# A graph layer whose blocks of the adjacency matrix stay on the chip: two adds fewer at a row's end, 25 slots, 66 blocks kept

## The chip, the cores and the metric

One core of one Trainium2 chip. The metric is device time in microseconds of one execution; three runs of the kernel before gave 824.78, 825.08 and 827.05.

## The reference

`x` is 8192 x 64 and `adj` 8192 x 8192, in fp32. The layer is

```python
h = jnp.maximum(_layernorm(x, axis=-1), 0.0)
A = adj + I                                   # 1 added on the diagonal
d = jax.lax.rsqrt(A.sum(axis=1))              # from the sum of each row
out = (d[:, None] * A * d[None, :]) @ (h @ W + b)
out = (out - out.mean(axis=0)) * rsqrt(out.var(axis=0) + 1e-5) * gamma + beta
x = x + leaky_relu(out, 0.01)
```

A column j of A is multiplied with row j of `h @ W + b`, scaled by d[j]; so no block of A can be multiplied before the rows that bear its column's number are summed in full.

## The kernel before, in words

The matrix is cut into 16 x 16 blocks of 512 x 512 (1 MiB each). Block (g, c) lies in block row g and block column c. Rows are worked in order. `y[c]` is the scaled right hand side for column c; it exists once row c is summed, scaled by GpSimd (lines 462 and 466).

- Blocks with c < g (`lower`) and the diagonal one are loaded as a tile, summed by VectorE into `racc`, and multiplied by TensorE as soon as y[c] is there.
- Blocks with c > g can't be multiplied yet. The next few of them (`BAND`, made by `kept_blocks`) are loaded as tiles, summed, and kept in their slots until y[c] exists. The others (`far`) are read once for the row sum only, in pieces of up to 1 MiB that ScalarE sums (line 601), and once more at the end (`again`), to be multiplied.
- `HELD` is the most slots that may be taken when a row ends, the closing block included; `SLOTS` is how many there are. The difference circulates there.

SP issues all loads in one fixed order; ahead of each it waits until the slot's former tile has been summed, multiplied or reduced (lines 426 to 434). `make_plan` fixes beforehand, with constants for the durations, which slot each load takes and in which order TensorE multiplies. At a row's end VectorE adds the second to last tile, folds four accumulators into one (lines 649 and 650), and adds the closing tile's four quarters to it (line 657); TensorE turns the sum by a product with ones (`degree`, line 519), VectorE or ScalarE puts the degree down (lines 666, 607), GpSimd raises it to -1/2 and scales y. The closing tile is loaded in two halves (lines 441, 442).

In rows 0 and 1 the layernorm and `h @ W` run beside the sums, in 8 chunks, tied to every third step of the load order (`prologue`); x and its scratch fill three slots until the last chunk is done. The output rows are closed (scaled, with their statistics) as their chains of products end; batch norm and the output come last.

Of the kernel before, what the change touches and what calls it, by code (L numbers as in the profile page):

```python
# [12 lines left out]
SLOTS = 24  # L13
HELD = 19
BANKS = 7
RESTART_BANK = {0: 0, 1: 6}
EVAC_AT = (8, 6)
# [60 lines left out]
def make_steps():  # L78
# [9 lines left out]
    for g in range(G):  # L88
        order = row_order(g)
        blocks = sum(not isinstance(c, tuple) for c in order)  # L90
        nth = 0
        for t, c in enumerate(order):
            if isinstance(c, tuple):
                step = new_step("far", g, None, t)
                fars += 1
                step["load"]["piece"], step["load"]["far"] = c, fars
            else:
                step = new_step("tile", g, c, t)
                nth += 1
                step["block"] = nth  # L100
                if nth == 1:
                    first_of_row = step["load"]
                elif nth == 2:
                    adds += 2
                    step["with"] = first_of_row
                    first_of_row["summed"] = step["load"]["summed"] = adds
                elif nth < blocks:
                    adds += 2
                    step["load"]["summed"] = adds
                else:  # L110
                    adds += RB
                    step["load"]["summed"] = adds
# [9 lines left out]
    for t, gc in enumerate(again):  # L122
# [4 lines left out]
        if t == 0:  # L127
            step["deg"] = G - 1
    return steps


LOAD, TURN, ADD, CLOSE, FOLD, PIECE = 2.49, 2.6, 2.42, 2.95, 2.0, 2.1
PRODUCT, COLD, DEGREE, SCALE = 1.97, 3.5, 1.6, 2.6


def make_plan(steps):
# [7 lines left out]
    waiting, y_at, begun = [], {}, set()  # L144
# [9 lines left out]
    def pe_step(until):  # L154
# [8 lines left out]
        start, u = max(best[0], now["pe"]), best[2]  # L163
        for d in waiting:
# [4 lines left out]
        if u["kind"] == "deg":  # L169
# [26 lines left out]
    reserved = []  # L196
    for step in steps:
        ld = step["load"]
        if step["kind"] in ("again", "xt") and not reserved:
            for _ in range(2):  # L200
                s = min(free_at, key=lambda q: (free_at[q], q))
                reserved.append((s, occupant.get(s)))
                del free_at[s]
# [20 lines left out]
        elif step["kind"] == "tile":  # L224
            if step["block"] > 1:
                while step["g"] >= 1 and step["g"] - 1 not in y_at:
                    assert pe_step(float("inf"))
                now["dve"] = max(now["dve"], ld["land"]) + (CLOSE if step["closes_row"] else ADD)
                if step["block"] == 2:
                    first = step["with"]  # L230
                    first["sum_end"] = now["dve"]
                    if "multiplied" in first:
                        free_at[first["slot"]] = max(first["multiplied"], now["dve"])
            ld["sum_end"] = now["dve"] if step["block"] > 1 else float("inf")
            enqueue_product(ld, False)
            if step.get("folds"):
                now["dve"] += FOLD
            if step["closes_row"]:
                at = now["dve"]
                u = dict(kind="deg", g=step["g"], seq=-1, ready=lambda at=at: at)  # L240
                waiting.append(u)
# [64 lines left out]
def layer_kernel(nc, xn_dram, xt, adj, adjt, consts, out):  # L306
# [3 lines left out]
    products, pe_order, z_slots = make_plan(steps)  # L310
# [3 lines left out]
    row_sum = {s["g"]: s["load"]["summed"] for s in steps if s["closes_row"]}  # L314
# [6 lines left out]
    with ExitStack() as ctx:  # L321
# [8 lines left out]
        racc = sb("racc", [P, RB, TS])  # L330
        zsave = sb("zsave", [P, TS])
        cst = sb("cst", [P, 4 * P + 2])
        ident, swap, w2 = cst[:, 0:P], cst[:, P:2 * P], cst[:, 2 * P:3 * P]
        ones, bias = cst[:, 3 * P:3 * P + F], cst[:, 3 * P + F:4 * P]
        gam, bet = cst[:, 4 * P:4 * P + 1], cst[:, 4 * P + 1:4 * P + 2]
        deg = sb("deg", [P, G, RB])
# [4 lines left out]
        mean, var, rstd = sb("mean", [P, CB]), sb("var", [P, CB]), sb("rstd", [P, CB])  # L341
        stats = sb("stats", [P, 12 * G + 3])
# [3 lines left out]
        rs = racc[:, 2]  # L346
        spread = [racc[:, j] for j in range(2)]
        dcol = [racc[:, 2 + j, 0:HALF] for j in range(2)]
# [4 lines left out]
        h_t = scratch[:, 2]  # L353

        acc = [ctx.enter_context(nc.psum_tensor(f"acc{j}", [P, TS], fp32)) for j in range(BANKS)]
        dps = ctx.enter_context(nc.psum_tensor("dps", [P, TS], fp32))
        m0 = acc[RESTART_BANK[1]]
# [56 lines left out]

        def prologue(n, stage):
# [6 lines left out]
        def _(sp):  # L422
            sp.dma_start(xn, xn_dram).then_inc(x_in, 16)
            for ld in loads:
                before = ld["before"]
                if before is not None:
                    if before["summed"] is not None:
                        sp.wait_ge(summed, before["summed"])
                    if before["far"] is not None:
                        sp.wait_ge(far_done, before["far"])  # L430
                    if before["product"] is not None:
                        sp.wait_ge(used, before["product"]["m"] + 1)
# [18 lines left out]
        def _(pool):  # L451
            nc.gpsimd.memset(power[:], -0.5).then_inc(power_set, 1)
            pool.wait_ge(power_set, 1)
            for step in steps:
                t = prologue(step["n"], 1)
                if t is not None:
                    pool.wait_ge(var_ready, t + 1)
                    nc.gpsimd.tensor_tensor(rstd[:], var[:], power[:], ALU.pow).then_inc(rstd_ready, 1)  # L458
                g = step["deg"]
                if g is not None:  # L460
                    pool.wait_ge(deg_ready, g + 1)
                    nc.gpsimd.tensor_tensor(dinv[:, g], deg[:, g], power[:, 0:RB], ALU.pow).then_inc(dinv_ready, 1)  # L462
# [5 lines left out]
            pool.wait_ge(const_in, 16)  # L468
# [11 lines left out]
        def _(pe):  # L480
            def product(u):
# [3 lines left out]
                if ld["split"] is not None:  # L485
                    wait_rest(pe, ld)
# [3 lines left out]
                if opens and ch["bank"] == RESTART_BANK[1]:  # L490
# [11 lines left out]
                for k in range(RB):  # L502
                    if k == 1 and u["g"] == u["c"]:
# [27 lines left out]
            def other_half(f):  # L531
# [3 lines left out]
                nc.tensor.matmul(swp, swap, stat(f, 0), start=True, stop=True).then_inc(swapped, 1)  # L535

            def h_transposed(t):
                pe.wait_ge(h_ready, t + 1)
                if t >= 1:
                    pe.wait_ge(x_ready, t)  # L540
                for r in range(RB):
                    mm = nc.tensor.transpose(m0[:, P * r:P * (r + 1)],  # L542
# [3 lines left out]
            def h_product(t):  # L546
                pe.wait_ge(ht_ready, t + 1)
                for r in range(RB):
                    mm = nc.tensor.matmul(m0[:, P * r:P * (r + 1)], h_t[:, P * r:P * (r + 1)], w2,  # L549
# [3 lines left out]
            pe.wait_ge(const_in, 16)  # L553
            made = spreads = swaps = 0
            for kind, u in pe_program:
                if kind in ("product", "deg"):
# [7 lines left out]
                if kind == "product":  # L564
                    product(u)
                elif kind == "deg":
# [12 lines left out]
        def _(act):  # L579
            act.dma_start(cst[:], consts).then_inc(const_in, 16)  # L580
            act.wait_ge(const_in, 16)
            for step in steps:
# [5 lines left out]
                if t is not None:  # L588
                    act.wait_ge(ht_tp, t + 1)
                    if t >= 1:  # L590
                        act.wait_ge(x_mm, t)
                    nc.scalar.activation(h_t.rearrange("p (q i) -> p i q", i=RB),  # L592
                                         m0[:].rearrange("p (i q) -> p i q", i=RB), ACT.Copy).then_inc(ht_ready, 1)
# [11 lines left out]
                if g is not None and not far_pieces(g):  # L605
                    act.wait_ge(deg_mm, g + 1)
                    nc.scalar.activation(deg[:, g], dps[:, 0:RB], ACT.Identity, bias=ones[:, 0:1]).then_inc(deg_ready, 1)  # L607
                if (step["g"], step["t"]) == EVAC_AT:
                    act.wait_ge(used, first_main_end + 1)
# [12 lines left out]
        def _(dve):  # L622
# [7 lines left out]
            link(nc.vector.memset(first_stat[:, 0:1], float(2 * HALF * (G - 1))))  # L630
            sums = 0
            for step in steps:
                ld, g = step["load"], step["g"]
                if step["kind"] == "tile":
                    wait_load(dve, ld)
                    if step["block"] >= 2 and not step["closes_row"]:
                        for a in range(2):
                            part = racc[:, 2 * a:2 * a + 2]
                            other = tile(step["with"]) if step["block"] == 2 else racc
                            if sums >= 2:  # L640
                                dve.wait_ge(summed, sums - 1)
                            if step["block"] == 2 and a == 1 and g >= 1:
                                dve.wait_ge(deg_mm, g)
                            nc.vector.tensor_tensor(part, tile(ld)[:, 2 * a:2 * a + 2], other[:, 2 * a:2 * a + 2],  # L644
                                                    ALU.add).then_inc(summed, 1)
                            sums += 1
                        if step["folds"]:
                            dve.wait_ge(summed, sums)
                            link(nc.vector.tensor_tensor(racc[:, 0:2], racc[:, 0:2], racc[:, 2:4], ALU.add))  # L649
                            link(nc.vector.tensor_tensor(rs, racc[:, 0], racc[:, 1], ALU.add))  # L650
                    if step["closes_row"]:
                        for k in range(RB):
                            if k == 2:
                                wait_rest(dve, ld)
                            if k >= 1:
                                dve.wait_ge(summed, sums)
                            nc.vector.tensor_tensor(rs, rs, tile(ld)[:, k], ALU.add).then_inc(summed, 1)  # L657
                            sums += 1
                        if pieces := far_pieces(g):
# [6 lines left out]
                            nc.vector.scalar_tensor_tensor(deg[:, g], dps[:, 0:RB], 1.0, farsum[:, g % 2],  # L666
                                                           ALU.add, ALU.add).then_inc(deg_ready, 1)
                t = prologue(step["n"], 0)
                if t is not None:
                    xs = xn[:, CB * F * t:CB * F * (t + 1)].rearrange("p (b f) -> p b f", f=F)  # L670
                    if t == 0:
                        dve.wait_ge(x_in, 16)
                        dve.wait_ge(const_in, 16)
# [89 lines left out]
```

## Time and profile before

| | |
|---|---|
| runs | 824.78, 825.08, 827.05 us (median 825.08) |
| profiled execution | 826.88 us, its span 824.8 us |
| TensorE (PE), matmul | 569.0 us, 69% |
| VectorE (DVE) | 523.5 us, 63% |
| ScalarE (ACT) | 142.9 us, 17% |
| GpSimd (POOL) | 64.4 us, 8% |
| mean granted clock of TensorE | 0.861 |
| DMA | 336.54 MB, mean 408 GB/s |

The profile names instructions by engine and line of the kernel. Of each engine it tells the busy time; the DMA row tells, for 40 equal slices of the span, how many tenths of the time the 16 DMA engines were busy. An engine's idle time before an instruction is put down to what ended it.

### The profile page before, as it was taken

How to read it: one execution, taken by the hardware profiler on the slowest of the kernel's cores; microseconds unless marked ns; L12 is line 12 of the kernel's file. 1: busy time of each engine (PE TensorE's matmuls, PEld its weight loads, DVE VectorE, ACT ScalarE, POOL GpSimd, SP SyncE). 2: the span in 40 equal slices, each digit the busy share in tenths (PEclk: the TensorE clock that was granted, in tenths of full speed). 3: DMA queues.
4: the chain of work that ended last, by engine and by line, in shares of the span. 5: the costliest groups of instructions: out<-in, count | busy, mean ns of one | idle time of the engine just before them, and what ended most of it. 6: DMA issues, size and time to landing. Idle time of an engine off the chain costs nothing.

```text
span 824.8 us, 11127 instructions
## 1 busy us (share of the span) xinstructions
PE 569.0 (69%) x4548; PEld 409.5 (50%) x4548; DVE 523.5 (63%) x576; ACT 142.9 (17%) x189; POOL 64.4 (8%) x62
## 2 busy tenths in 40 slices
PE   0434435526374758595767877989898989998883
PEld 0323224324253637373646564758585856655541
DVE  2594585354566879787989899999999911001113
ACT  3712853443322020202010000000000000000002
POOL 0221010000000000000010101010101021111100
PEclk9999657859595959696969797989898989999997
DMA  9999999999999999999999899999999999999993
GB/s 369 422 420 419 393 422 395 421 420 421 417 421 421 419 412 414 414 416 422 416 414 420 366 413 419 417 423 419 421 419 420 419 420 420 421 421 421 420 416 140
DMA packets 50882, 336.54 MB, mean 408 GB/s; under 512 B 5520, under 2 KB 5520, under 8 KB 15120
## 3 DMA queue, kind: packets, MB, share of 16 engines
q1 hardware_dynamic: 50688, 335.57, 98.5%
q8 instruction: 37, 0.61, 0.3%
q10 hardware_dynamic: 144, 0.26, 0.1%
q14 instruction: 13, 0.11, 0.0%
HBM read 333.71 MB, written 2.10 MB: 407 GB/s over the span
## 4 chain that ended last, share of the span: by engine, by line
DMA 32%; issue 28%; PE 27%; DVE 8%; POOL 3%; ACT 1%; SPq 0%; DVEq 0%; ACTq 0%; POOLq 0%
DMA tiles<-adjt_dram 31%; PE acc L509 24%; DVE racc L644 2%; POOL rstd L458 2%; PE dps L519 1%; DMA cst<-consts_dram 1%; DVE racc L657 1%; POOL dinv L462 1%; PE acc L542 1%; DVE mean L676 1%; DVE var L685 1%; PE dps L527 1%; PE acc L506 1%; DVE tiles L678 1%; POOL y L466 0%
## 5 line engine op out<-in xcount | busy, mean ns | idle before, releaser
L509 PE MATMUL acc<-tiles,y 128*64 128x256 f32 x4096 | 501.4, 405 | 69.8 <-DMA tiles<-adjt_dram 50.7
L509 PEld LDWEIGHTS acc<-tiles,y 128*64 128x64 f32 x4096 | 346.5, 146 | 203.2 <-DMA tiles<-adjt_dram 65.0
L644 DVE TENSOR_TENSOR racc<-tiles,racc 128x1024 f32<-128x1024 f32 x300 | 353.8, 1228 | 36.6 <-DMA tiles<-adjt_dram 25.8
L601 ACT ACTIVATE tiles<-tiles 128x2048 f32<-128x2048 f32 (+3 forms) x72 | 113.0, 1572 | 230.0 <-DMA tiles<-adj_dram 230.0
L519 PE MATMUL dps<-cst,racc 128*128 128x1 f32 x128 | 28.1, 341 | 113.4 <-DVE racc L657 113.4
L519 PEld LDWEIGHTS dps<-cst,racc 128*128 128x128 f32 x128 | 26.8, 309 | 122.6 <-DVE racc L657 120.3
L705 DVE TENSOR_TENSOR tiles<-acc,racc 128x256 f32<-128x256 f32 x16 | 6.7, 416 | 113.4 <-PE acc L509 113.4
L644 DVE TENSOR_TENSOR racc<-tiles 128x1024 f32<-128x1024 f32 x32 | 38.5, 1235 | 54.2 <-DMA tiles<-adjt_dram 50.5
L462 POOL TENSOR_TENSOR dinv<-deg,power 128x4 f32<-128x4 f32 x16 | 21.3, 1329 | 547.0 <-DVE deg L666 357.5
L657 DVE TENSOR_TENSOR racc<-racc,tiles 128x512 f32<-128x512 f32 x64 | 44.3, 692 | 3.3
L607 ACT ACTIVATE deg<-dps,cst 128x4 f32<-128x4 f32 x5 | 1.3, 264 | 244.1 <-PE dps L519 244.1
L542 PE MATMUL acc<-cst,tiles 128*128 128x128 f32 x32 | 8.2, 409 | 34.0 <-DVE tiles L691 17.4
L549 PE MATMUL acc<-cst,tiles 128*128 128x128 f32 x64 | 15.2, 413 | 22.9 <-ACT tiles L592 22.9
L615 ACT ACTIVATE racc<-dps 128x256 f32<-128x256 f32 x16 | 6.2, 385 | 139.1 <-PE dps L527 134.1
L549 PEld LDWEIGHTS acc<-cst,tiles 128*128 128x128 f32 x64 | 13.0, 301 | 26.0 <-ACT tiles L592 25.5
L472 POOL TENSOR_TENSOR racc<-cst,dinv 128x512 f32<-128x512 f32 x16 | 16.6, 1040 | 86.6 <-PE dps L527 86.6
L542 PEld LDWEIGHTS acc<-cst,tiles 128*128 128x128 f32 x32 | 5.4, 207 | 35.7 <-issue 18.4
L458 POOL TENSOR_TENSOR rstd<-var,power 128x8 f32<-128x8 f32 x8 | 14.9, 1868 | 70.6 <-DVE var L686 70.6
L649 DVE TENSOR_TENSOR racc<-racc 128x1024 f32<-128x1024 f32 x16 | 19.6, 1225 | 0.5
L666 DVE SCALAR_TENSOR_TENSOR deg<-dps,farsum 128x4 f32<-128x4 f32 x11 | 1.8, 161 | 22.1 <-PE dps L519 22.1
L713 DVE COPY stats<-dps 128x6 f32<-128x6 f32 x16 | 2.6, 162 | 19.8 <-PE dps L535 19.8
L676 DVE TENSOR_REDUCE mean<-tiles 128x8 f32<-128x512 f32 x8 | 5.5, 683 | 14.8 <-DMA cst<-consts_dram 8.9
(40 smaller groups left out, 148.6 us busy)
## 6 DMA issues: line engine op xcount, KB each, us to landing
tiles<-adjt_dram SPq DMA_DIRECT2D x240, 1024.0 KB, 18.3
tiles<-adj_dram SPq DMA_DIRECT2D x43, 1024.0 KB, 16.0
tiles<-adjt_dram SPq DMA_DIRECT2D x32, 512.0 KB, 15.2
tiles<-adj_dram SPq DMA_DIRECT2D x20, 768.0 KB, 17.3
tiles<-xn_dram SPq DMA_DIRECT2D x1, 2048.0 KB, 8.7
tiles<-xt_dram SPq DMA_DIRECT2D x2, 1024.0 KB, 26.5
out_dram<-tiles SPq DMA_DIRECT2D x4, 256.0 KB, 2.5
out_dram<-tiles SPq DMA_DIRECT2D x2, 512.0 KB, 2.7
```

The costliest lines, as they stand in the source:

```text
L458: nc.gpsimd.tensor_tensor(rstd[:], var[:], power[:], ALU.pow).then_inc(rstd_ready, 1)
L462: nc.gpsimd.tensor_tensor(dinv[:, g], deg[:, g], power[:, 0:RB], ALU.pow).then_inc(dinv_ready, 1)
L472: nc.gpsimd.tensor_tensor(spread[f % 2].rearrange("p (k i) -> p k i", i=P), ident.unsqueeze(1).to_broadcast([P, RB, P]), dinv[:, ch["g"]]. ...
L509: mm = nc.tensor.matmul(row[F * h:F * (h + 1), :], y[:, RB * u["c"] + k, :], tile(ld)[:, k, HALF * h:HALF * (h + 1)], start=opens and k == ...
L519: mm = nc.tensor.matmul(dps[:, k:k + 1], rs[:, P * k:P * (k + 1)], ones[:, 0:1], start=True, stop=True)
L542: mm = nc.tensor.transpose(m0[:, P * r:P * (r + 1)], xc[:, 2 * r:2 * r + 2, :].rearrange("p b f -> p (b f)"), ident)
L549: mm = nc.tensor.matmul(m0[:, P * r:P * (r + 1)], h_t[:, P * r:P * (r + 1)], w2, start=True, stop=True)
L601: last = nc.scalar.activation(piece(ld)[:, r], piece(ld)[:, r], ACT.Copy, accum_out=farpart[:, g % 2, k + r, at:at + 1])
L644: nc.vector.tensor_tensor(part, tile(ld)[:, 2 * a:2 * a + 2], other[:, 2 * a:2 * a + 2], ALU.add).then_inc(summed, 1)
L649: link(nc.vector.tensor_tensor(racc[:, 0:2], racc[:, 0:2], racc[:, 2:4], ALU.add))
L657: nc.vector.tensor_tensor(rs, rs, tile(ld)[:, k], ALU.add).then_inc(summed, 1)
L676: link(nc.vector.tensor_reduce(mean[:].unsqueeze(2), xs, AX.X, ALU.add))
```

## The change

The kept blocks go from 62 to 66, the slots from 24 to 25, `HELD` from 19 to 21. The sums get two accumulators instead of four, in `racc` (two quarters wide) and `rs`. The first block of a row is added to itself, half on half, at once; each later block takes two adds, the second on the result of the first. The fold is one add. Of the closing tile VectorE adds only the second half to `rs`; the first half is summed by TensorE with ones, into the same PSUM columns, before the rows' degree. Space comes from smaller constants (a part of them lies in the scratch slot), and from `zsave` and the statistics, which move into a slot taken out of circulation at row 13; so the copy of bank 0 moves from row 8 to row 13. The transposes and the products of the layernorm get a bank each. The last load of all is split too. One step of the last statistics goes.

```diff
-SLOTS = 24
-HELD = 19
+SLOTS = 25
+HELD = 21
+LATE_ROW = 13
-EVAC_AT = (8, 6)
+LN_BANKS = (5, 6)
+EVAC_AT = (LATE_ROW, 3)
...
+    steps[-1]["load"]["split"] = G
...
-LOAD, TURN, ADD, CLOSE, FOLD, PIECE = 2.49, 2.6, 2.42, 2.95, 2.0, 2.1
-PRODUCT, COLD, DEGREE, SCALE = 1.97, 3.5, 1.6, 2.6
+LOAD, TURN, FIRST, ADD, CLOSE, FOLD, PIECE = 2.49, 2.6, 1.25, 2.5, 1.5, 0.75, 2.1
+PRODUCT, COLD, PART, DEGREE, SCALE = 1.97, 3.6, 2.9, 1.5, 2.8
...
         for d in waiting:
-            if d["kind"] == "deg" and d["ready"]() < start + PRODUCT:
-                start, u = max(start, d["ready"]()), d
+            if d["kind"] != "product" and u["kind"] == "product":
+                r = d["ready"]()
+                if r is not None and r < start + length:
+                    start, u = max(start, r), d
...
+        if (step["g"], step["t"]) == (LATE_ROW, 0) and step["kind"] != "again":
+            reserve()
...
+        def wait_slot(eng, before):
+            if before["summed"] is not None:
+                eng.wait_ge(summed, before["summed"])
+            if before["split"] is not None:
+                eng.wait_ge(deg_mm, before["split"] + 1)
...
-            def degree(g):
-                pe.wait_ge(summed, row_sum[g])
+            def half_sum(g):
+                ld = closing_load[g]
+                wait_load(pe, ld)
                 if g >= 1:
                     pe.wait_ge(deg_ready, g)
-                for k in range(RB):
-                    mm = nc.tensor.matmul(dps[:, k:k + 1], rs[:, P * k:P * (k + 1)], ones[:, 0:1], start=True, stop=True)
+                for k in range(RB // 2):
+                    for r in range(RB):
+                        nc.tensor.matmul(dps[:, r:r + 1], tile(ld)[:, k, P * r:P * (r + 1)], ones[:, 0:1],
+                                         start=k == 0 and r == 0, stop=False)
+
+            def degree(g):
+                pe.wait_ge(summed, closing_load[g]["summed"])
+                for r in range(RB):
+                    mm = nc.tensor.matmul(dps[:, r:r + 1], rs[:, P * r:P * (r + 1)], ones[:, 0:1],
+                                          start=False, stop=r == RB - 1)
                 mm.then_inc(deg_mm, 1)
...
             def h_transposed(t):
                 pe.wait_ge(h_ready, t + 1)
                 if t >= 1:
+                    pe.wait_ge(ht_ready, t)
...
+                    if step["block"] == 1:
+                        if sums:
+                            dve.wait_ge(summed, sums)
+                        nc.vector.tensor_tensor(racc[:], tile(ld)[:, 0:2], tile(ld)[:, 2:4], ALU.add).then_inc(summed, 1)
+                        sums += 1
+                    elif not step["closes_row"]:
                         for a in range(2):
...
+                            dve.wait_ge(summed, sums)
+                            nc.vector.tensor_tensor(racc[:], racc[:], tile(ld)[:, 2 * a:2 * a + 2],
                                                     ALU.add).then_inc(summed, 1)
                             sums += 1
+                    if step["folds"]:
...
+                        link(nc.vector.tensor_tensor(rs[:], racc[:, 0], racc[:, 1], ALU.add))
+                    if step["closes_row"]:
+                        wait_rest(dve, ld)
+                        for k in range(2, RB):
                             dve.wait_ge(summed, sums)
+                            nc.vector.tensor_tensor(rs[:], rs[:], tile(ld)[:, k], ALU.add).then_inc(summed, 1)
                             sums += 1
```

## Rows read from the trace of the kernel before

**Rows 1.** The page: busy time by engine, GB/s in 40 slices, the loads' queue.

```profile
PE 569.0 (69%) x4548; PEld 409.5 (50%) x4548; DVE 523.5 (63%) x576; ACT 142.9 (17%) x189; POOL 64.4 (8%) x62
...
DMA  9999999999999999999999899999999999999993
...
q1 hardware_dynamic: 50688, 335.57, 98.5%
```

**Rows 2.** Windows: from:to, length, busy us by engine (instructions), clock, DMA share, GB/s.

```profile
85.00:90.00 5.00, 1.69 (x9) 1.43 (x10) 2.58 (x5) 5.00 (x7) 1.64 (x1) 0.69 0.80 292
...
120.00:130.00 10.00, 9.41 (x71) 6.47 (x68) 9.75 (x10) 0.00 (x0) 0.00 (x0) 0.78 0.97 359
130.00:300.00 170.00, 87.40 (x648) 64.00 (x648) 96.21 (x101) 57.03 (x64) 6.92 (x9) 0.74 1.02 420
300.00:455.00 155.00, 116.94 (x968) 88.93 (x968) 131.55 (x123) 11.91 (x25) 6.79 (x8) 0.84 1.01 416
455.00:470.00 15.00, 13.26 (x80) 8.32 (x82) 11.58 (x15) 0.00 (x0) 2.62 (x2) 0.64 0.85 345
470.00:660.00 190.00, 168.72 (x1472) 130.00 (x1469) 178.13 (x160) 1.05 (x4) 9.92 (x8) 0.92 1.01 419
660.00:800.00 140.00, 127.66 (x1078) 79.05 (x1074) 18.39 (x52) 6.03 (x16) 18.18 (x18) 0.98 1.01 421
```

**Rows 3.** Single DMA issues at 215.9, 306.5, 347.0, 388.1, 424.7, 465.9, 505.6 us; us to landing.

```profile
tiles<-adjt_dram SPq DMA_DIRECT2D x1, 1024.0 KB, 8.4
...
tiles<-adjt_dram SPq DMA_DIRECT2D x1, 1024.0 KB, 6.1
...
tiles<-adjt_dram SPq DMA_DIRECT2D x1, 1024.0 KB, 5.7
...
tiles<-adjt_dram SPq DMA_DIRECT2D x1, 1024.0 KB, 8.3
...
tiles<-adjt_dram SPq DMA_DIRECT2D x1, 1024.0 KB, 7.0
...
tiles<-adjt_dram SPq DMA_DIRECT2D x1, 1024.0 KB, 4.9
...
tiles<-adjt_dram SPq DMA_DIRECT2D x1, 1024.0 KB, 6.3
```

**Rows 4.** Timeline of VectorE at the end of row 10: start us, us, instruction.

```profile
454.07 1.23 DVE L649 TENSOR_TENSOR racc<-racc 128x1024 f32<-128x1024 f32 x1
455.33 0.69 DVE L650 TENSOR_TENSOR racc<-racc 128x512 f32<-128x512 f32 x1
456.06 2.94 DVE L657 TENSOR_TENSOR racc<-racc,tiles 128x512 f32<-128x512 f32 x4
...
462.36 2.36 DVE L644 TENSOR_TENSOR racc<-tiles 128x1024 f32<-128x1024 f32 x2
```

**Rows 5.** The same timeline, TensorE and GpSimd.

```profile
456.74 3.68 PE L509 MATMUL acc<-tiles,y 128*64 128x256 f32 x16 [7.33 <-DMA tiles<-adjt_dram]
...
460.35 1.87 PE L519 MATMUL dps<-cst,racc 128*128 128x1 f32 x8
...
462.49 1.96 POOL L462 TENSOR_TENSOR dinv<-deg,power 128x4 f32<-128x4 f32 x1 [38.84 <-DVE deg L666]
464.53 0.66 POOL L466 TENSOR_TENSOR y<-y,dinv 128x256 f32<-128x256 f32 x1
```

**Rows 6.** Waits of SP, 455 to 475 us: us in total, times, longest.

```profile
SPq L432 <- PE acc L509: 22.0, 6, 16.0
```

**Rows 7.** Timeline of the end: the last product, two steps of the last statistics.

```profile
809.85 1.95 PE L509 MATMUL acc<-tiles,y 128*64 128x256 f32 x16
...
814.75 0.16 DVE L730 TENSOR_TENSOR fin<-mv,fin 128x1 f32<-128x1 f32 x1
814.94 0.16 DVE L731 TENSOR_TENSOR fin<-cst,fin 128x1 f32<-128x1 f32 x1
```

**Rows 8.** Timeline of rows 0 and 1: ScalarE's longest idle time of 80 to 92 us.

```profile
84.73 0.63 ACT L586 ACTIVATE tiles<-tiles 128x512 f32<-128x512 f32 x1 [8.38 <-DVE tiles L678]
```

More of the change, by code:

```diff
@@ L100, in make_steps @@
                 step["block"] = nth
[L101 to L112, printed above, removed]
+                adds += 1 if nth == 1 else 2
+                step["load"]["summed"] = adds
+                if nth == blocks:
                     step["load"]["split"] = g
@@ L143, in make_plan @@
     occupant = {}
-    waiting, y_at, begun = [], {}, set()
+    waiting, y_at, begun, parts_done = [], {}, set(), set()
     now = dict(pe=0.0, dve=15.0, act=15.0, load=6.0)
@@ L163, in pe_step @@
         start, u = max(best[0], now["pe"]), best[2]
+        length = COLD if start > now["pe"] + 4.0 else PRODUCT
         for d in waiting:
-            if d["kind"] == "deg" and d["ready"]() < start + PRODUCT:
-                start, u = max(start, d["ready"]()), d
+            if d["kind"] != "product" and u["kind"] == "product":
+                r = d["ready"]()
+                if r is not None and r < start + length:
+                    start, u = max(start, r), d
         waiting.remove(u)
         pe_order.append(u)
-        if u["kind"] == "deg":
+        if u["kind"] == "part":
+            now["pe"] = start + PART
+            parts_done.add(u["g"])
+        elif u["kind"] == "deg":
             now["pe"] = start + DEGREE
@@ L196, in make_plan, with reserve @@
     reserved = []
+    def reserve():
+        s = min(free_at, key=lambda q: (free_at[q], q))
+        reserved.append((s, occupant.get(s)))
+        del free_at[s]
     for step in steps:
         ld = step["load"]
[L199 to L203, printed above, removed]
+        if (step["g"], step["t"]) == (LATE_ROW, 0) and step["kind"] != "again":
+            reserve()
+        if step["kind"] in ("again", "xt") and len(reserved) == 1:
+            reserve()
+            reserve()
         while min(free_at.values()) > now["load"] - 2 * LOAD and pe_step(min(free_at.values())):
@@ L224, in make_plan @@
         elif step["kind"] == "tile":
-            if step["block"] > 1:
-                while step["g"] >= 1 and step["g"] - 1 not in y_at:
+            if step["block"] == 1 and step["g"] >= 1 and far_pieces(step["g"] - 1):
+                while step["g"] - 1 not in y_at:
                     assert pe_step(float("inf"))
[L228 to L234, printed above, removed]
+            took = CLOSE if step["closes_row"] else FIRST if step["block"] == 1 else ADD
+            now["dve"] = max(now["dve"], ld["land"]) + took
+            ld["sum_end"] = now["dve"]
             enqueue_product(ld, False)
-            if step.get("folds"):
+            if step["folds"]:
                 now["dve"] += FOLD
             if step["closes_row"]:
-                at = now["dve"]
-                u = dict(kind="deg", g=step["g"], seq=-1, ready=lambda at=at: at)
-                waiting.append(u)
+                g, at = step["g"], now["dve"]
+                half_landed = ld["land"] - LOAD / 2
+                waiting.append(dict(kind="part", g=g, seq=-2, ready=lambda at=half_landed: at))
+                waiting.append(dict(kind="deg", g=g, seq=-1, ready=lambda g=g, at=at: at if g in parts_done else None))
         elif step["kind"] == "again":
@@ L309, in layer_kernel @@
     steps = make_steps()
-    products, pe_order, z_slots = make_plan(steps)
+    products, pe_order, reserved = make_plan(steps)
+    z_slots = reserved[1:]
     chains, finals, pe_program = make_chains(products, pe_order)
@@ L313, in layer_kernel @@
     xt_loads = [ld for ld in loads if ld["kind"] == "xt"]
-    row_sum = {s["g"]: s["load"]["summed"] for s in steps if s["closes_row"]}
+    closing_load = {s["g"]: s["load"] for s in steps if s["closes_row"]}
     row_end = {s["g"]: s["n"] for s in steps if s["closes_row"]}
@@ L329, in layer_kernel @@
         y = sb("y", [P, NB, F])
[L330 to L336, printed above, removed]
+        racc, rs = sb("racc", [P, 2, TS]), sb("rs", [P, TS])
+        cst = sb("cst", [P, P + F + 2])
+        ident, ones = cst[:, 0:P], cst[:, P:P + F]
+        gam, bet = cst[:, P + F:P + F + 1], cst[:, P + F + 1:P + F + 2]
+        deg = sb("deg", [P, 2, RB])
         farpart = sb("farpart", [P, 2, RB, 3])
@@ L413, in wait_rest @@
             eng.wait_ge(split_in, 16 * (ld["split"] + 1))
+        def wait_slot(eng, before):
[3 more added lines that the diff above has]
+                eng.wait_ge(deg_mm, before["split"] + 1)
+            if before["far"] is not None:
+                eng.wait_ge(far_done, before["far"])
+            if before["product"] is not None:
+                eng.wait_ge(used, before["product"]["m"] + 1)
         def prologue(n, stage):
@@ L426, in _ @@
                 if before is not None:
[L427 to L432, printed above, removed]
+                    wait_slot(sp, before)
                 elif ld["slot"] in X_SLOTS or ld["slot"] == SCRATCH_SLOT:
@@ L489, in product @@
                 opens = first and ch["opens_bank"]
-                if opens and ch["bank"] == RESTART_BANK[1]:
+                if opens and ch["bank"] in LN_BANKS:
                     pe.wait_ge(x_ready, CH)
@@ L502, in product @@
                 for k in range(RB):
+                    if k == 2 and ld["split"] is not None:
+                        wait_rest(pe, ld)
                     if k == 1 and u["g"] == u["c"]:
@@ L534, in other_half @@
                     pe.wait_ge(other_stat, f)
-                nc.tensor.matmul(swp, swap, stat(f, 0), start=True, stop=True).then_inc(swapped, 1)
+                for h in range(2):
+                    mm = nc.tensor.matmul(swp[F * h:F * (h + 1)], ident[:, F * (1 - h):F * (2 - h)], stat(f, 0),
+                                          start=True, stop=True)
+                mm.then_inc(swapped, 1)
             def h_transposed(t):
@@ L565, in _ @@
                     product(u)
+                elif kind == "part":
+                    half_sum(u["g"])
                 elif kind == "deg":
@@ L645, in _ @@
                                                     ALU.add).then_inc(summed, 1)
                             sums += 1
-                        if step["folds"]:
-                            dve.wait_ge(summed, sums)
[L649 to L657, printed above, removed]
+                    if step["folds"]:
+                        dve.wait_ge(summed, sums)
+                        if g >= 1:
+                            dve.wait_ge(deg_mm, g)
+                        link(nc.vector.tensor_tensor(rs[:], racc[:, 0], racc[:, 1], ALU.add))
```

80 lines of the change are left out of this document (38 added, 42 removed).

## The prediction

> **What bounds the kernel now.** I read the 40 slices first, then stretches, then the queue, then one row end. The DMA engines are at nine tenths or more in all slices but the last, while no compute engine is over 69% of the span [rows 1]. In stretches without disturbance they move 419 to 421 GB/s [rows 2]; a 1 MiB tile (1.049 MB) then takes 2.49 us. So the bytes set the time, and the question for each edit is only whether it takes bytes out, or lets the queue run dry. Against 420 GB/s four stretches lose time [rows 2]: 85 to 90 us (292 GB/s, 5 x 0.305 = 1.5 us), 120 to 130 (359, 1.5 us), 300 to 455 (416, 1.5 us in all), 455 to 470 (345, 2.7 us). That is 7.2 us; the first two lie in rows 0 and 1, while the layernorm of x is worked off, the others at row ends.
>
> Why a row end runs dry is seen at the end of row 10. SP waits 16.0 us at the longest for a slot that a product must free [rows 6]. VectorE folds and closes the row from 454.07 to 459.00, 4.93 us [rows 4]; TensorE has put a product of the next row in between (456.74 for 3.68 us) and starts the degree only at 460.35, for 1.87 us; GpSimd takes 1.96 and 0.66 us for the scale and y [rows 5]. Only y releases the held blocks. The load issued then needs 4.9 us to land; others later in the same burst waited behind a full queue. At the other row ends the scarcest issue landed after 8.4, 6.1, 5.7, 8.3, 7.0 and 6.3 us (ends of rows 4, 6, 7, 8, 9 and 11) [rows 3]. Taking 4.9 as the dry value, their spare is 3.5, 1.2, 0.8, 3.4, 2.1, 1.4 us, and that of row 10 none.
>
> **The change part by part.**
>
> *Bytes.* Of the 120 blocks above the diagonal 62 are kept and 58 read twice; with 66 kept, 54 are. Tiles go from 198 to 202, far pieces from 58 to 54 MiB, blocks read again from 58 to 54: 4 MiB less of 320 (335.57 MB [rows 1]). 4 x 1.049 MB / 420 GB/s = 10.0 us. This lies on the bound itself; nothing hides it.
>
> *Slots.* At the ends of rows 4, 5, 6, 7, 9, 10 and 11 the old plan has 24 - 19 = 5 slots that circulate, the new one 25 - 21 = 4; rows 8, 12, 13 go from 6, 7, 10 to 5, 6, 9. One slot less is 2.49 us less of loads ahead. By itself this eats the spares above: row 6 then loses 1.3 us, row 7 1.7, row 9 0.4, row 10 2.5, row 11 1.1; rows 4 and 8 nothing. Sum 7.0 us.
>
> *The shorter row end.* VectorE's fold goes from 1.26 + 0.73 us (starts 454.07, 455.33, 456.06) to the 128x512 one alone, 0.73; the close from four adds in 2.94 to two of 0.73 [rows 4]. 4.93 becomes 2.2: 2.7 us less. TensorE sums the first half of the closing tile itself: 8 matmuls in the form of the degree's 4, so 2 x 1.87 = 3.7 us at the same clock [rows 5]. They can begin with the first half, 1.25 us before the rest lands, and so end 2.5 us after it, about when VectorE ends the last tile's adds (it runs roughly a tile behind), the fold and the close. Where VectorE is prompt they may cost up to 1 us, else nothing. The plan now also lets the half sum and the degree go ahead of a product that would delay them; at row 10 that product delayed the degree by 460.35 - 459.00 = 1.35 us. Against this the adds of one tile now depend on each other. Independent, two take 2.36 us; dependent ones start 1.26 apart (454.07 to 455.33) [rows 4], so 2.52, just over the load's 2.49. Over 14 tiles of a full row that leaves VectorE 14 x 0.03 = 0.4 us later, plus 0.16 in the last tile. Net, y is earlier by 2.7 - 0.6 = 2.1 us, 3 at row 10, with 1 and 3.5 as bounds. A full row costs VectorE 1.26 + 14 x 2.52 + 0.73 + 1.46 = 38.7 us under 16 x 2.49 = 39.8, so it isn't the bound, by 1.1 us a row.
> So earlier y nearly pays for the slot: of the 7.0 us some 1.5 remain, mostly at rows 10 and 11, which no far piece follows, and against those 4.2 us go that the row ends lose now. The first block of a row is also added at once, without waiting for the second, which frees its slot earlier. I take 3.2 us left in place of 4.2: a gain of 1.0, with -4 and +7 as ends.
> VectorE's rule weighed: the Trainium skill (VectorE: DVE Perf Modes, "The DRAIN you can't avoid") says that ops chained without semaphores take as long as with one after each. By that the new dependence is free and y is 0.6 us earlier still, some 2 us less in all. The rows differ: two independent adds take 2.36 us, two dependent starts are 1.26 apart [rows 4]; I go by the rows.
>
> *The clock.* The first burst products run at 3.68 us, at half clock (TensorE had idled) [rows 5]; one at 2.4 GHz takes 1.95 [rows 7]. Half sums and degree now keep TensorE busy before y, so a burst may start warm: 0 to 1.7 us a row end. I take 0, as 455 to 470 has PE busy 13.26 of 15 us and a mean clock of only 0.64 [rows 2].
> The Trainium skill (TensorE: Matmul & The Clock Gate, Part 1) says that half rate is the default and that activity releases it. By it the half sums would warm the burst; the sum would fall by 1 to 2 us. The stretch of rows 2 just named, busy for most of its time and yet at 0.64, speaks against counting on it.
>
> *Rows 0 and 1.* Row 0 has 16 steps in place of 19, so one layernorm chunk less stands ahead of its close in VectorE's order (the chunk's VectorE work is some 4 us, the added tile's 2.5, the close's saving 2.7), and ScalarE, which stood idle 8.38 us for xc of a chunk [rows 8], has two or three of row 1's pieces behind the last chunk instead of five or six. The transpose no longer waits for the chunk before to leave its bank. I take 2.0 of the 3.0 us back; bounds +3 (a later end of layernorm holds its three slots) and -3.
>
> *The end.* The last load is split, so half of the last product, 1.95 us [rows 7], is done before its rest lands: -1.0. One VectorE step of 0.2 us leaves the last statistics (L730 to L731 becomes one) [rows 7]: -0.2. The swap in two halves, the constants in two transfers and the copy of bank 0 at row 13 cost nothing: the first is 6 columns, the second stands beside the loads, the third waits for a slot where 9 circulate. If that cover fails, each is under 1 us. The half sums add some 3 us of TensorE to each of rows 13 to 15, which it works almost full, but 660 to 800 has PE busy 127.66 of 140 us [rows 2] with less to do than before, so a backlog is caught up there; if not, up to +3.
>
> *Sum.* -10.0 - 1.0 - 2.0 - 1.2 = -14.2. The profiled execution took 826.88 us (span 824.8, 2.1 around it), 1.8 over the median of 825.08: 812.7 against the one, 810.9 against the other. I say 812.
>
> **The rivals.**
> *A. Bytes without the early y.* If static order or a late half sum leaves y where it was, the seven row ends lose the 7.0 us more: -10.0 - 2.0 - 1.2 + 7.0 = -6.2, 820. For it: the half sums must be over before the degree, and VectorE's lag grows in rows 10 and 11. Against: 2.7 us of adds surely go.
> *B. Four slots starve (slower).* If y comes later than now by 2 us, because TensorE stands in order at a half tile or the half sums at half clock end after VectorE, each scarce row end loses 2.49 + 2 less its spare: 1.0, 3.3, 3.7, 1.1, 2.4, 4.5, 3.1 (rows 4, 6 to 11), 19 us: -13.2 + 19 = +6, 832. It decides from y some 1.2 us later than now. For it: row 10 already stalls with five. Against: TensorE idles 7 us ahead of the degree there.
> *C. VectorE becomes the bound.* A dependent pair over 2.61 us makes full rows longer than their loads; at 2.7 the five full rows cost 1.4 us each: -14 + 7 = 819.
> *D. All better.* No stall at any row end and a warm clock: 4 us more, 807.
>
> **How the numbers follow.** Forecast 0.50 (own range 808 to 817), A 0.20, C 0.08, D 0.08, B 0.14. A result within 0.3% (2.5 us, which measurement can't tell from none) comes from the lower end of B and the upper one of A and C: 0.08. Faster 0.80, slower 0.12. 8 in 10 lie in 806 to 825.
>
> **What would show it.** Right: 331.4 MB or so on the input queue; the four adds and the wide fold gone; from fold to the close's end about 2.2 us; 16 more TensorE passes a row; y some 2 us earlier; 85 to 90 and 120 to 130 us near 420 GB/s; the last product half done before its load. Wrong: issues after a row end that land in 4.9 us at many row ends, GB/s under 400 there; VectorE busy all through rows 11 to 15 with loads waiting for adds; or the layernorm ending after 96 us.

## The result, and the profile after

Five runs of the changed kernel: 815.61 to 820.51 us, median 818.15, against 825.08 in its comparison; ratio 0.9909, interval 0.9888 to 0.9929. The forecast of 812 was 6 us too low. The time lies in the wide range (806 to 825) and next to rival A (820), but 1 us outside the forecast's own 808 to 817. The profiled execution took 817.73 us, span 815.9: 8.9 us less span. That is more than the 6.9 us between the medians, since the profiled execution of the kernel before lay 1.8 us above its median and this one 0.4 us below.

The page of the changed kernel (busy time, loads' queue), against [rows 1]:

```profile
PE 604.1 (74%) x4836; PEld 467.6 (57%) x4836; DVE 527.1 (65%) x552; ACT 135.5 (17%) x181; POOL 65.6 (8%) x62
...
q1 hardware_dynamic: 50224, 331.37, 98.7%
```

The bytes fell as worked out (335.57 to 331.37 MB). Windows of the changed kernel, against [rows 2] (columns as there):

```profile
85.00:90.00 5.00, 2.54 (x10) 2.25 (x11) 2.50 (x6) 4.98 (x5) 1.64 (x1) 0.50 1.03 419
...
120.00:130.00 10.00, 5.02 (x40) 4.28 (x37) 9.52 (x9) 0.00 (x0) 0.00 (x0) 0.90 1.02 418
130.00:405.00 275.00, 197.25 (x1497) 155.09 (x1497) 186.41 (x174) 60.23 (x80) 13.20 (x14) 0.80 1.01 417
405.00:555.00 150.00, 124.06 (x988) 98.16 (x990) 132.34 (x118) 3.57 (x11) 10.00 (x8) 0.84 0.99 398
555.00:660.00 105.00, 97.64 (x846) 75.25 (x842) 98.41 (x83) 0.53 (x2) 4.75 (x4) 0.92 1.01 420
```

Both early stalls are gone. From 405 to 555 us, the ends of rows 9 to 12, the queue moves 398 GB/s; the kernel before moves 410 in the same stretch:

```profile
405.00:555.00 150.00, 116.45 (x974) 86.14 (x972) 135.71 (x128) 3.09 (x10) 9.95 (x8) 0.85 1.00 410
```

Every row loads 16 MiB, 39.9 us undisturbed, so the time between the landings of two rows' closing tiles, less 39.9, is what a row end costs. Worked out so from the DMA records of each profiled execution (us; one execution each, good to about half a microsecond; a landing is here the last byte's, and the semaphore that tells of it comes some 1.8 us later; e1 to e11 are the experiments below):

```
ends of rows   0,1  2-8    9   10   11   12  13,14  sum
before         2.7  1.7  0.6  3.0  0.3  0.1   0.3   8.8
changed        0.1  3.0  1.5  2.8  3.0  0.9   0.3  11.7
e1             1.3  1.1  0.4  1.8  1.7  0.1   0.3   6.7
e2             0.3  4.8  2.9  3.3  4.6  1.5   0.4  17.7
e3             2.7  3.2  0.7  0.6  1.2  1.1   0.4   9.9
e4             3.8  5.3  2.3  3.4  3.8  0.1   0.3  19.1
e5             0.1  4.5  1.0  2.9  3.3  0.5   0.3  12.5
e6             0.1 10.4  1.5  0.4  2.5  0.4   0.3  15.7
e7             1.5  2.8  1.4  2.7  2.5  0.7   0.4  11.9
e8             3.4  2.4  0.7  3.0  0.3  0.1   0.3  10.2
e9             0.1  3.0  1.3  1.6  1.1  1.3   0.3   8.7
e10            0.1  1.2  0.4  1.5  1.9  0.3   0.3   5.6
e11            0.0  2.8  0.4  1.2  1.5  0.1   0.3   6.3
```

The account of the 8.9 us: the blocks read again, from the last closing tile to the last landing, take 141.1 us in place of 151.5 (-10.4); rows 0 and 1 lose 2.6 less; the other row ends lose 5.5 more; the first closing tile lands 0.5 earlier; from the last landing to the end it is 16.7 us in place of 17.5 (-0.8).

The end of row 10 in the changed kernel (timeline, TensorE, VectorE, GpSimd, then SP), against [rows 4, 5]; its closing tile had landed in full at 451.6:

```profile
441.12 12.84 DVE L670 TENSOR_TENSOR racc<-racc,tiles 128x1024 f32<-128x1024 f32 x10 [0.21 <-DMA tiles<-adjt_dram]
452.21 3.57 PE L530 MATMUL dps<-cst,tiles 128*128 128x1 f32 x16 [5.96 <-DMA tiles<-adjt_dram]
453.99 0.69 DVE L677 TENSOR_TENSOR rs<-racc 128x512 f32<-128x512 f32 x1
454.71 1.42 DVE L682 TENSOR_TENSOR rs<-rs,tiles 128x512 f32<-128x512 f32 x2
456.19 1.86 PE L536 MATMUL dps<-cst,rs 128*128 128x1 f32 x8 [0.40 <-DVE rs L682]
457.98 8.25 PE L518 MATMUL acc<-tiles,y 128*64 128x256 f32 x54
458.33 1.93 POOL L471 TENSOR_TENSOR dinv<-deg,power 128x4 f32<-128x4 f32 x1 [38.82 <-DVE deg L691]
460.34 0.86 POOL L475 TENSOR_TENSOR y<-y,dinv 128x256 f32<-128x256 f32 x1
...
461.75 7.71 SPq L453 DMA_DIRECT2D tiles<-adjt_dram  x5
```

Fold to close takes 2.1 us in place of 4.9, y is 3.2 us earlier after the landing. But y's burst (the products that y lets go) isn't what frees the first slot: TensorE goes from half sums (3.57 us) and degree (1.86) straight to the next row's first product, 457.98 to 461.7, and only then, at 461.75, does SP issue. Four slots hold 4 x 2.49 = 10 us of loads after 451.6, so the queue is dry before. This issue and the one after row 11, at 505.00, as single issues (columns as in [rows 3]):

```profile
tiles<-adjt_dram SPq DMA_DIRECT2D x1, 1024.0 KB, 4.8
...
tiles<-adjt_dram SPq DMA_DIRECT2D x1, 1024.0 KB, 4.7
```

Both are at the dry value; row 11's had 1.4 us of spare before. These two ends lose 5.8 of the 11.7 us; the others were not followed instruction by instruction.

### The profile page after: what moved, and what is told of

Its sections match the earlier page's. It is cut to its first block, busy times and chain, and to the rows that moved or that the text cites. A ratio compares the mean times of both kernels' runs of the same rounds, so it can differ in the third digit from the quotient of the medians.

```text
span 815.9 us, 11697 instructions
## 1 busy us (share of the span) xinstructions
PE 604.1 (74%) x4836; PEld 467.6 (57%) x4836; DVE 527.1 (65%) x552; ACT 135.5 (17%) x181; POOL 65.6 (8%) x62
## 3 DMA queue, kind: packets, MB, share of 16 engines
q1 hardware_dynamic: 50224, 331.37, 98.7%
## 4 chain that ended last, share of the span: by engine, by line
issue 32%; PE 25%; DVE 24%; DMA 14%; POOL 3%; ACT 1%; DVEq 0%; ACTq 0%; POOLq 0%; SPq 0%
PE acc L518 23%; DVE racc L670 19%; DMA tiles<-adjt_dram 13%; POOL tiles L467 2%; DMA tiles<-consts_dram 1%; PE dps L536 1%; POOL dinv L471 1%; DVE rs L682 1%; PE dps L545 1%; POOL y L475 1%; DVE tiles L710 1%; DVE tiles L701 1%; DVE tiles L703 0%; DVE rs L677 0%; PE acc L563 0%
## 5 line engine op out<-in xcount | busy, mean ns | idle before, releaser
L670 DVE TENSOR_TENSOR racc<-racc,tiles 128x1024 f32<-128x1024 f32 x340 | 418.0, 1229 | 58.2 <-DMA tiles<-adjt_dram 37.5
L530 PE MATMUL dps<-cst,tiles 128*128 128x1 f32 x256 | 49.9, 325 | 74.7 <-DMA tiles<-adjt_dram 74.7
L530 PEld LDWEIGHTS dps<-cst,tiles 128*128 128x128 f32 x256 | 48.8, 293 | 81.4 <-DMA tiles<-adjt_dram 81.4
L536 PE MATMUL dps<-cst,rs 128*128 128x1 f32 x128 | 29.8, 354 | 26.5 <-DVE rs L682 26.5
L665 DVE TENSOR_TENSOR racc<-tiles 128x1024 f32<-128x1024 f32 x16 | 19.6, 1227 | 40.2 <-DMA tiles<-adjt_dram 39.6
L536 PEld LDWEIGHTS dps<-cst,rs 128*128 128x128 f32 x128 | 28.5, 328 | 27.7 <-DVE rs L682 27.7
L572 PE MATMUL acc<-tiles 128*128 128x128 f32 x64 | 14.0, 387 | 23.6 <-ACT tiles L618 23.6
L563 PE MATMUL acc<-cst,tiles 128*128 128x128 f32 x32 | 8.4, 413 | 30.5 <-DVE tiles L716 30.5
L682 DVE TENSOR_TENSOR rs<-rs,tiles 128x512 f32<-128x512 f32 x32 | 22.1, 692 | 1.1
L467 POOL TENSOR_TENSOR tiles<-tiles,power 128x8 f32<-128x8 f32 x8 | 14.9, 1868 | 70.9 <-DVE tiles L711 70.9
```

The lines of the kernel that those rows point to most:

```text
L467: nc.gpsimd.tensor_tensor(rstd, var, power[:], ALU.pow).then_inc(rstd_ready, 1)
L530: nc.tensor.matmul(dps[:, r:r + 1], tile(ld)[:, k, P * r:P * (r + 1)], ones[:, 0:1], start=k == 0 and r == 0, stop=False)
L536: mm = nc.tensor.matmul(dps[:, r:r + 1], rs[:, P * r:P * (r + 1)], ones[:, 0:1], start=False, stop=r == RB - 1)
L563: mm = nc.tensor.transpose(h_tp[:, P * r:P * (r + 1)], xc[:, 2 * r:2 * r + 2, :].rearrange("p b f -> p (b f)"), ident)
L572: mm = nc.tensor.matmul(h_mm[:, P * r:P * (r + 1)], h_t[:, P * r:P * (r + 1)], w2, start=True, stop=True)
L665: nc.vector.tensor_tensor(racc[:], tile(ld)[:, 0:2], tile(ld)[:, 2:4], ALU.add).then_inc(summed, 1)
```

## The experiments

Theory: with four slots a row end waits for the first product of the next row, which stands behind half sums and degree at half clock. Rivals: VectorE's dependent adds; the half sums as such; the slots alone. All ratios are to the kernel before.

**e1.** `HELD = 20`.

> The changed kernel with HELD 20 instead of 21: 64 blocks kept, five slots circulate at a row's end, 2 MiB more to load. Theory (four slots hold 9.96 us of loads after the closing tile, and the first of them comes free only 10.1 us after it): the loss at the row ends falls from about 9 us to 2 to 3, the bytes cost 5.0 us more; 816.5, in 815 to 818. Rival (the loss comes from TensorE and VectorE at the row's end, whatever the slots): the loss stays, 823.

818.01 us, 0.9902 (0.9882 to 0.9922). The row ends from row 2 on lose 5.4 us in place of 11.6. The fall of 6.2 us speaks for the theory and against the rival (823), though more was left than the 2 to 3 us forecast; 2 MiB more (5.0 us) and 1.2 us at rows 0 and 1 eat the gain up.

**e2.** The half sums go, VectorE adds all four quarters.

```diff
-                waiting.append(dict(kind="part", g=g, seq=-2, ready=lambda at=half_landed: at))
+                parts_done.add(g)
...
+                        for k in range(RB):
+                            if k == 2:
+                                wait_rest(dve, ld)
```

> The changed kernel without the half sums on TensorE: VectorE adds all four quarters of the closing tile, 1.45 us more, and TensorE is rid of 3.6 us at half clock. Theory (the half sums lie beside VectorE's work and pay): the degree starts 1.4 us later and so does the first slot's release; 3 to 5 us slower than the changed kernel, 821 to 823. Rival (the half sums hold TensorE back and keep its first product late): 3 us faster, 815.

824.29 us, 0.9984 (0.9973 to 0.9994), 6 us slower than the changed kernel; the row ends from row 2 on lose 17.4 us. The half sums are worth their time: TensorE waits for VectorE at the end of row 10, where they would have lain.

```profile
461.19 1.87 PE L538 MATMUL dps<-cst,rs 128*128 128x1 f32 x8 [11.41 <-DVE rs L685]
```

**e3.** Wide matmuls ahead of the half sums of rows 4 to 11.

```diff
+WARM_ROWS, WARM_AHEAD, WARM_N = range(4, 12), 2, 14
...
+                    wait_load(pe, warm_load[g][-1 - WARM_AHEAD])
+                    for _ in range(WARM_N):
+                        nc.tensor.matmul(dps[:, HALF + 8:HALF + 8 + 3 * F], ident, cst[:, 0:3 * F], start=True, stop=True)
```

> The changed kernel with 14 matmuls of 192 columns on constants, their result unused, ahead of the half sums of rows 4 to 11, begun when the third to last tile of the row has landed. Theory (what keeps the first slot is the half clock: 3.6 us of half sums, 1.9 of degree, 3.7 of first product): half sums 1.9, product 1.9, the first slot comes free near 8.3 us instead of 10.1; the loss at row ends falls from 9 to about 3; 812, in 810 to 814. Rival (VectorE's lag sets it, since the degree waits for VectorE's close): 816 to 818. If the matmuls delay the half sums: 820 or more.

816.79 us, 0.9887 (0.9870 to 0.9904). Its timeline at the end of row 10 (closing tile landed at 453.6):

```profile
450.49 6.50 PE L533 MATMUL dps<-cst 128*128 128x192 f32 x28 [1.98 <-DMA tiles<-adjt_dram]
456.83 1.84 PE L543 MATMUL dps<-cst,tiles 128*128 128x1 f32 x16
458.53 1.03 PE L549 MATMUL dps<-cst,rs 128*128 128x1 f32 x8
459.49 10.80 PE L519 MATMUL acc<-tiles,y 128*64 128x256 f32 x98
```

Half sums 1.84 us, degree 1.03, products 1.9: all at the upper level (1.00 is 2.4 GHz, 0.50 is 1.2; granted clock 1.00 from 456.8 to 461.5 us; in the changed kernel 0.50 from 452.2 to 461.7), though the half sums start later. The first issue comes 7.9 us after the landing in place of 10.1, and rows 9 to 12 lose 3.6 us in place of 8.2. At rows 4 to 8 nothing is gained: the wide matmuls took up to 7.52 us (row 4) and held the half sums up, and the first products behind the degree took 3.5 to 3.7 us again, at rows 4 to 6 after 2.12 us of idling for y. Rows 0 and 1 lose 2.7 us, which e3 doesn't touch. So the median shows 1.4 us of 4.6, and its interval overlaps that of the changed kernel: the mechanism is seen in the profile of rows 10 and 11, not in the time, and the forecast of 812 was missed.

**e4.** The kernel before with `HELD = 20`.

> The kernel before with HELD 20: its old row end and 24 slots, but four of them circulate and 64 blocks are kept; row 0 has 16 steps as in the changed kernel. Theory (the earlier y of the new end pays for part of the slot, and the stalls at 85 to 130 us go with row 0's fewer steps): bytes -5.0, rows 0 and 1 -3.0, row ends lose 11 to 13 us instead of 4; 824 to 826. Rival (early y is worth nothing): row ends lose 9 us as in the changed kernel, 822. If the stalls at 85 to 130 us stay: 3 us more in either.

832.25 us, 1.0074 (1.0054 to 1.0095): slower than before, beyond either expectation, also with the 3 us for the early stalls. Without rows 0 and 1 the row ends lose 15.3 us, against 6.1 with five slots: one slot costs the old row end 9.2 us, not the 7.0 that the spares gave. The changed kernel, with four slots too, loses 11.6: the new row end is worth 3.7 us there. With five slots it is worth 0.7 (6.1 before, 5.4 in e1). The loss after row 0 is gone (0.1), so row 0's 16 steps do that; the one after row 1 is not (3.8).

**e5.** y of rows 0 and 1 later in the plan.

```diff
+Y_LATE = {0: 15.8, 1: 19.2}
...
-            y_at[u["g"]] = now["pe"] + SCALE
+            y_at[u["g"]] = now["pe"] + SCALE + Y_LATE.get(u["g"], 0.0)
```

> The changed kernel, with y of rows 0 and 1 put 15.8 and 19.2 us later in the plan, about where the trace has them; nothing else. In the changed kernel's profile rows 1 and 2 lost 0.1 us, in that of the kernel with wide matmuls ahead of the half sums, whose rows 0 to 2 are the same, 2.7, as SP stood at a slot that the plan took to be free long before. Theory (that loss is a matter of which slot the plan names, decided by a microsecond or two from one execution to the next): no loss there in any execution, the median 1 to 2 us lower, 816 to 817, and the runs closer together. Rival (VectorE's late close of row 1 starves the queue whatever the slot): 818 and the same spread.

817.76 us, 0.9893 (0.9880 to 0.9906). Rows 0 and 1 lose 0.1, here and in e6, e9, e10 and e11, which have the same edit (0.1 at most); with the old plan it is 0.1, 0.3, 1.3, 1.5 and 2.7 (changed, e2, e1, e7, e3; in these rows e7 and e3 are the same as the changed kernel). So the loss after row 1 hung on the slot that the plan named, and the changed kernel's profile had caught a lucky execution. The median moved by less than the runs spread, and not to the 816 to 817 forecast.

**e6.** As e5, with 10 matmuls ahead of the half sums, 8 between them and the degree, 7 or 3 after it, of 120 columns where e3 has 192.

```diff
+WARM = {g: (10, 8, 7 if g < 7 else 3 if g < 10 else 0) for g in range(3, 13)}
...
+                    nc.tensor.matmul(dps[:, at:at + 120], ident, cst[:, 0:120], start=start, stop=start)
```

> The later y of rows 0 and 1 in the plan, and wide matmuls on constants around the row ends of rows 3 to 12: 10 from the landing of the third to last tile, 8 between half sums and degree, 7 after the degree in rows 3 to 6 and 3 in rows 7 to 9. Theory (the half clock holds the first slots): first products at 1.9 us in rows 4 to 12, row ends lose 3 to 4 us in place of 11.6, no loss in rows 1 and 2; 811 to 813. Rival (VectorE's lag sets y, and the bursts wait for y): rows 4 to 9 lose as much as before, 815 to 816.

823.49 us, 0.9963 (0.9938 to 0.9987), the runs from 816.94 to 828.75: a miss. At the end of row 4 the clock had not risen when the eight came, and they held the degree back. It stayed at 0.50 throughout, though TensorE was busy for 16.23 of 16.5 us (the last line, columns as in [rows 2]):

```profile
204.82 4.62 PE L533 MATMUL dps<-cst 128*128 128x120 f32 x20 [5.80 <-DMA tiles<-adjt_dram]
209.23 3.42 PE L545 MATMUL dps<-cst,tiles 128*128 128x1 f32 x16
212.52 3.75 PE L533 MATMUL dps<-cst 128*128 128x120 f32 x16
216.06 1.72 PE L553 MATMUL dps<-cst,rs 128*128 128x1 f32 x8
...
204.80:221.30 16.50, 16.23 (x74) 15.93 (x75) 7.21 (x9) 7.88 (x10) 1.62 (x2) 0.50 1.00 401
```

Row 5 went the same way; of the 10.4 us that rows 2 to 8 lose, these two ends make up most. At row 6 the half sums took 1.85 us, at the upper level. What made the difference no run separates.

**e7.** Two adds a row cut to two columns.

```diff
+                            few = slice(0, 1 if a and step["block"] in (5, 9) and 4 <= g <= 12 else TS)
```

> The changed kernel, with the second add of the 5th and 9th block of rows 4 to 12 cut to 2 of its 1024 columns, so that these rows' sums lack those blocks' second halves: VectorE has 2.2 us less in each of these rows, and its lag at the row's end is gone. Theory (half sums and close end within half a microsecond of each other, so less VectorE work alone moves the degree by 0.3 to 0.9 us): 1 to 3 us faster than the changed kernel, 815 to 817. Rival (the 2.59 us of a dependent pair is what starves the queue): row ends lose 5 us less, 812 to 813.

818.64 us, 0.9915 (0.9902 to 0.9927): nothing, not even the 1 us that the theory gave. VectorE now idles ahead of the last ten adds, and still folds 2.8 us after the closing tile's landing (2.4 in the changed kernel):

```profile
442.51 12.84 DVE L671 TENSOR_TENSOR racc<-racc,tiles 128x1024 f32<-128x1024 f32 x10 [2.08 <-DMA tiles<-adjt_dram]
455.38 0.69 DVE L678 TENSOR_TENSOR rs<-racc 128x512 f32<-128x512 f32 x1
```

So the fold hangs on the last tiles' landing, not on a backlog. Rival C and a backlog of dependent adds are out as a cause. The adds of the last tiles stay on the path, as the degree waits for VectorE's close, by 0.40 us at row 10 of the changed kernel.

**e8.** The kernel before with 10 wide matmuls at the ends of rows 3 to 12.

> The kernel before, with 10 matmuls of 192 columns on constants at the end of rows 3 to 12, from the landing of the third to last tile and ahead of whatever TensorE does next. Theory (the half clock costs at row ends in the kernel before too): of the 6 us that rows 2 to 13 lose there 2 to 3 go; 822 to 823. Rival (with five slots only the one row end that ran dry can gain): 824.

826.05 us, 0.9999 (0.9990 to 1.0008). It doesn't test what it should: the matmuls ended 4 us before the next product, which ran at half clock again:

```profile
450.80 3.52 PE L522 MATMUL dps<-cst 128*128 128x192 f32 x20
458.37 3.68 PE L510 MATMUL acc<-tiles,y 128*64 128x256 f32 x16 [4.06 <-DMA tiles<-adjt_dram]
```

The granted clock is 1.00 while the wide matmuls run and 0.50 in that product. What the clock costs the kernel before stays open.

**e9, e10, e11.** e5 with e3's matmuls at rows 9 to 11; the same with `HELD = 20`; e5 with one slot less taken at rows 10 and 11:

```diff
-            if all(t < HELD for t in taken[g:c + 1]):
+            if all(taken[r] < HELD - (r in (10, 11)) for r in range(g, c + 1)):
```

> The changed kernel with the later y of rows 0 and 1 in the plan and 14 wide matmuls on constants ahead of the half sums of rows 9, 10 and 11 only, where the kernel that had them in rows 4 to 11 lost 3.6 us between the ends of rows 9 and 13 in place of 8.2. Theory (half clock at the ends of rows 9 to 11 holds the first slots): those 4 to 5 us go and nothing comes in elsewhere; 813 to 814. Rival (what is gained there is lost again later, TensorE being behind): 816 to 817.

> The same with HELD 20: 64 blocks kept, five slots circulate, 2 MiB more. Theory: 5.0 us more bytes, and the row ends, which with five slots lost 6.7 us without wide matmuls, lose 3 to 4; 815 to 816, so four slots with a full clock are the better by 1 to 2 us. Rival (with five slots the full clock removes all row end stalls): 813.

> The changed kernel with the later y of rows 0 and 1 in the plan and one slot less taken at the ends of rows 10 and 11 (five circulate there, and at the end of row 9 by what follows from it); 65 blocks kept, 1 MiB more. Theory (the loss sits where no far piece follows and four slots hold 9.96 us of loads): 2.5 us of bytes against 4 us of stall at rows 9 to 12; 815.5 to 816.5. Rival (the loss moves to rows 4 to 8): 818.

815.06 (0.9866, 0.9845 to 0.9887), 815.98 (0.9873, 0.9855 to 0.9892), 815.07 us (0.9868, 0.9850 to 0.9886). e9 and e11 have the lowest medians, 3 us under the changed kernel; the three can't be told apart, and the intervals of all three overlap e5's. In e9 rows 9 to 12 lose 5.3 us, less than in e5 (7.7) and more than in e3: row 10's first product still took 3.2 us, after TensorE had waited 1.34 us for VectorE ahead of the degree; row 11's took 1.9. In e10 rows 9 to 12 lose 4.1 us, as much as in e1 without wide matmuls (4.0), though its time is as forecast. TensorE waited 1.76 and 2.47 us for VectorE behind the half sums of rows 10 and 11, and the first products ran at half clock again (granted 0.50 from 455.9 to 459.5 us and from 497.9 to 501.5). So e10 doesn't show what a full clock is worth with five slots. e11 gets as far without any matmul for the clock: a fifth slot at three row ends for 1 MiB (rows 9 to 12 lose 3.2 us).

## Why the prediction was right and wrong

- *Bytes, -10.0.* Right: 331.37 MB on the queue, -10.4 us in the last stretch.
- *Slots and the shorter row end, -1.0.* This step failed; it measured +5.5. The prediction set 7.0 us for the slot and 8.0 for the shorter row end against the 4.2 lost before. By the runs 6.1 were lost before, the slot costs 9.2 (e4) and the shorter end gives back 3.7. The adds (4.9 to 2.1 us) and y (3.2 us earlier at row 10) came as forecast. Wrong was the sentence that "earlier y nearly pays for the slot". Where no far piece follows, the first slots come free by the next row's first products, not by y's burst. At row 11 the kernel before did that product ahead of the degree. Its slot came 10.4 us after the landing, with VectorE's sum of the same tile, which had waited for the degree:

```profile
499.62 3.68 PE L509 MATMUL acc<-tiles,y 128*64 128x256 f32 x16 [9.09 <-DMA tiles<-adjt_dram]
...
504.42 1.23 DVE L644 TENSOR_TENSOR racc<-tiles 128x1024 f32<-128x1024 f32 x1 [1.06 <-PE dps L519]
```

The changed kernel does the product behind half sums and degree and has the slot after 10.7 us. There the slot's price, 2.7 us more at row 11, is paid in full. At row 10 the earlier degree paid for it (release after 13.5 us, now 10.1). The rest of the 5.5, 3.0 us at rows 2 to 9 and 12, was not traced to an instruction.
- *The clock, 0.* The value held for the changed kernel: the products after the half sums took 3.7 us. That it was part of the price of the row ends, 4.6 us at rows 9 to 12 by e3 and 2.4 by e9 against e5, I had not seen. The rule of the Trainium skill (TensorE: Matmul & The Clock Gate, Part 1) that activity releases the clock is borne out by the wide matmuls of e3 (granted 1.00 behind them); by it the half sums should have done so too, and they did not (granted 0.50 to the end of the product).
- *Dependent adds, 2.52.* They cost more, 12.84 us for ten, 2.57 a pair: a tile's second add starts 1.26 us after its first, but the next tile's first 1.33 us after that. e7 shows that the backlog from it cost nothing at the end.
- *Rows 0 and 1, -2.0.* -2.6 in the profile, but by luck for the part after row 1.
- *The end, -1.2.* -0.8 by the DMA records, and most of the 1.0 for the split load didn't come. The last product ran in one piece behind the closing of the row before. From its start to the end of the program it is 0.3 us less than before [rows 7], about the step that went:

```profile
800.77 0.60 PE L545 MATMUL dps<-racc,cst 128*64 128x256 f32 x4
801.21 1.90 PE L518 MATMUL acc<-tiles,y 128*64 128x256 f32 x16
```

Rival B did not come about, as y came earlier, but one of the signs of being wrong did: issues that land at the dry value at rows 10 and 11, and 398 GB/s from 405 to 555 us. Rival A had the time nearly right by luck: it had y no earlier than before, but y was early, and it wasn't what the slots waited for. That the time lies in the wide range is owed to A's price in it, not to the mechanism that was forecast.

## What to carry to other kernels

With few buffers in circulation, list for each tight place which instruction frees the next buffer, and what stands ahead of it on its engine; a stage made shorter pays only if it lies on that path. Hold the load ahead that is left (buffers times transfer) against that release time, place by place: one buffer more where it is tight may be worth more than one more everywhere. A wait decided by a plan's guess can differ by microseconds between executions, so one profile of it proves little.

## What the runs showed of the hardware

TensorE's clock, by the granted clock of each stretch. At the end of row 10 of the changed kernel matmuls of one column kept TensorE busy for 5.4 us by the profile (3.57 and 1.86), and the product behind them still ran at 1.2 GHz, 3.7 us (granted 0.50). In e3, behind 28 passes of 192 columns (6.50 us), they took 1.84 and 1.03 us and the product 1.9, at 2.4 GHz (granted 1.00). In e6, at row 4, passes of 120 columns and of one kept TensorE busy for 16.23 of 16.5 us at 0.50; at row 6 of the same run the clock had risen by the half sums (1.85 us). After 4.06 us of idling it had fallen again (e8). Width and number of the matmuls were not varied apart, so the runs give no rule.
